# One division per tile, zero rows from ScalarE's queue, contexts read in place

## The chip, the cores and the metric

The kernel runs on one core of a Trainium2 chip. The metric is the device time of one execution in microseconds (us), the median of several runs. Such a time is compared only with runs of the other kernel on the same chip.

## The reference: what is computed

A decoder layer on 1024 tokens (16 sequences of 64) of 256 features, three parts with a residual each:

```python
x = x + attn(layernorm(x))            # a gated scan over 64 tokens, ternary weights
x = x + xattn(layernorm(x), ctx)      # cross attention, this case's part
x = x + ffn(layernorm(x))             # gelu(x @ w0) * (x @ w1) @ w2 in fp8

def xattn(x, c):                      # b = 16 sequences, channels 64, "time" 256
    q, k, v = Wq x + bq, Wk c + bk, Wv c + bv      # 8 heads of 8 channels
    q, k = rope(q), rope(k)
    p = softmax(q k^T / sqrt(8))      # 256 x 256 per head and sequence
    return Wo (p v) + bo
```

The 64 tokens of a sequence are the channels of the cross attention, and the 256 features its positions: for each of 16 sequences and 8 heads a score matrix of 256 by 256.

## The kernel before

The program is written out engine by engine: each engine has its own list of instructions, run in order, and waits on semaphores. All three parts stand one after the other; the cross attention and the way into the feed-forward part are what is touched.

**A tile** is two sequences (128 partitions), so there are 8 tiles, j = 0 to 7. Heads are handled as 4 units u of 4 heads (u // 2 is the half b, u % 2 the group hg). Each tile's scores are made twice: once with queries on the partitions (`scores`, L1584, banks 0 and 1 of PSUM), only so that VectorE can take each row's negated maximum (`maxima`, L1159, 16 reductions of 128x512 in a tile), and once turned, keys on the partitions (`turned`, L1615, banks 2 to 5), where ScalarE takes the exponential (`exps`, L768, 8 in a tile). The turned scores come out with the maximum already subtracted, since one row in four of the query stack `qst` holds the negated maxima and the key stack holds ones against it. These rows have to be zero while `scores` runs, and hold the maxima while `turned` runs.

**SyncE's queue** (SP) builds the stacks by transfers inside SBUF. In a step j it issues in this order: `context(j+3)` (a copy of a context tile into `ctxt`, which `project_qk` reads), `maxima(j,1)`, `value_context(j+1)` (the same context copied into `ctxv`, which `values` reads), `keys(j+2,0)` and `queries(j+2,0)` (three transfers each, L342 and L349, then the zero row, L350), `maxima(j+1,0)` (L356), and `keys` and `queries` of the other half. The keys wait for GpSimd, which multiplies by the rotary tables and splits into two fp16 parts (L479 to L494); GpSimd waits for ScalarE's `rotary` (L659), and that for TensorE's `project_qk` (L1465) at the end of a step.

**TensorE's step j** has eight `turned` blocks, each with four score matmuls of tile j+1 between its own, and after each block half of a unit's weighted values (`weigh`, L1632, into bank 6). The two scores of a block may only be written when VectorE has reduced the two before (only banks 0 and 1 serve them). Bank 7 is shared by everything small; `take` passes it on, each user waiting for the reader of the one before. These are `values` (L1569), `maxima` (transposing the negated maxima, L1646), `divide` (L1656), `back` (L1664) and `output` (L1670).

**The division.** The weighted values of a half b, with the sum of the exponentials as a ninth row of every head, are copied from bank 6 by ScalarE (`weighted`, L774, into `oS[b]`). TensorE turns them by four transposes of 128x128 (L1656), VectorE takes 16 reciprocals a partition (L1166) and multiplies (L1170). This happens twice for a tile: `divide(j,0)` at the end of step j, after `project_qk`, and `divide(j,1)` in the middle of step j+1, between the fourth and the fifth score block there. VectorE's list has the two divisions at the corresponding places, among its reductions.

Of the kernel before, what the change touches and what calls it, by code (L numbers as in the profile page):

```python
# [18 lines left out]
P = 128  # L19
# [17 lines left out]
GRP = 4  # L37
# [31 lines left out]
def decoder(nc, x, ctx, w_in, w_dt, w_x, w_out, chan, norm_w, att_qk, att_w, att_b, rope, ident, w_gate, w_lin, out):  # L69
# [4 lines left out]
    with ExitStack() as es:  # L74
# [83 lines left out]
        rec = sb("rec", [P, 16])  # L158
# [4 lines left out]
        vst = [dtt[:, 2 * i:2 * i + 2].rearrange("p b (k h d) -> p b k h d", k=2, h=HEADS) for i in range(2)]  # L163
        tqk = taps[:, 0:2].rearrange("p n a t -> p n (a t)").rearrange("p n (r t) -> p n r t", r=2)
        rot = [taps[:, 2, 2 * i:2 * i + 2].rearrange("p a t -> p (a t)") for i in range(2)]
        ctxt = [taps[:, 3, 2 * i:2 * i + 2].rearrange("p a t -> p (a t)") for i in range(2)]
        ctxv = xmw[:, 3]
# [92 lines left out]
        ctxv_in = sem("ctxv_in")  # L260
        ctxt_in = [sem(f"ctxt_in{i}") for i in range(2)]
# [42 lines left out]
        def _(sp):  # L304
# [54 lines left out]
            def context(i, c):  # L359
                j, slot = 2 * i + c, c % 2  # L360
                if not (isinstance(j, int) and j < 2):
                    sp.wait_ge(qk_full, j - 1)
                sp.dma_start(ctxt[slot], X[:, bass.ds(j, 1), :].rearrange("p a d -> p (a d)")).then_inc(
                    ctxt_in[slot], 16)

            def value_context(j):
                if not (isinstance(j, int) and j < 1):
                    sp.wait_ge(v_full, j)
                sp.dma_start(ctxv, X[:, bass.ds(j, 1), :].rearrange("p a d -> p (a d)")).then_inc(ctxv_in, 16)
# [13 lines left out]
            def step(i, c, last=9):  # L383
                if last > 3:
                    context(i, c + 3)
                maxima(i, c, 1)
                if last > 1:
                    value_context(2 * i + c + 1)
                if last > 2:
                    keys(i, c + 2, 0)  # L390
                    queries(i, c + 2, 0)
                if last > 1:
                    maxima(i, c + 1, 0)
                if last > 2:
                    keys(i, c + 2, 1)
                    queries(i, c + 2, 1)
# [130 lines left out]
        def _(act):  # L527
# [216 lines left out]
            def values(i, c):  # L744
                j, slot = 2 * i + c, c % 2
                act.wait_ge(v_full, j + 1)
                if isinstance(j, int) and j < 2:
                    act.wait_ge(vpad, 8)
                else:
                    act.wait_ge(pv_ok, 4 * (j - 2) + 4)  # L750
                v = ps[:, 7, :].rearrange("p (k c h d) -> p k c h d", k=4, c=2, h=HEADS)
# [110 lines left out]
        def _(dve):  # L862
# [300 lines left out]
            def divide(j, b):  # L1163
                dve.wait_ge(nm_full, 2 * j + b + 1)
                w = ps[:, 7, :].rearrange("p (n h r) -> p n h r", n=4, h=GRP)
                dve.reciprocal(rec[:].rearrange("p (n h) -> p n h", n=4), w[:, :, :, HD]).then_inc(nm_rec, 1)  # L1166
                dve.wait_ge(nm_rec, 2 * j + b + 1)
                if b == 0 and not (isinstance(j, int) and j < 1):
                    dve.wait_ge(at_full, j)
                dve.tensor_tensor(att.rearrange("p q (b c) -> p (q b) c", b=2)[:, :, 32 * b:32 * b + 32].rearrange(  # L1170
                    "p n (h d) -> p n h d", h=GRP), w[:, :, :, 0:HD],
                                  rec[:].rearrange("p (n h a) -> p n h a", n=4, a=1).to_broadcast([P, 4, GRP, HD]),
                                  ALU.mult).then_inc(nm_read, 1)
# [28 lines left out]
            def step(i, c, last=9):  # L1202

                j = 2 * i + c
                first = isinstance(j, int) and j == 0

                def more(u, pair):
                    if last > 1:
                        maxima(j + 1, u, pair)

                if last > 3:
                    stats(j + 3)
                    dve.wait_ge(n_st, j + 4)
                more(0, 0)
                more(0, 1)
                if last > 3:
                    moments(j + 3)
                more(1, 0)
                if not first:
                    divide(j - 1, 1)  # L1220
                more(1, 1)
                if last == 1:
                    variances(*FSPAN[0])
                more(2, 0)
                more(2, 1)
                more(3, 0)
# [4 lines left out]
                more(3, 1)  # L1231
                divide(j, 0)
# [46 lines left out]
            divide(NT - 1, 1)  # L1279
# [14 lines left out]
        def _(pe):  # L1294
# [155 lines left out]
            def project_qk(i, c):  # L1450
# [9 lines left out]
                pe.wait_ge(ctxt_in[slot], 16 * (i + c // 2 + 1))  # L1460
                for r in range(2):
                    for n in (1, 0):
                        seq = slice(64 * n, 64 * n + 64)
                        for k, src in enumerate((x1n, ctxt[slot])):
                            last = pe.matmul(ps[64 * k:64 * k + 64, p + n, r * D:(r + 1) * D], attqk[seq, k, r],  # L1465
                                             src[seq], start=True, stop=True)
# [97 lines left out]
            def values(i, c):  # L1564
                j, slot = 2 * i + c, c % 2
                take(v_read, j + 1)
                pe.wait_ge(ctxv_in, 16 * (j + 1))
                for k in range(2):
                    last = pe.matmul(ps[:, 7, k * P:(k + 1) * P], ctxv[:, k * P:(k + 1) * P], attw[:, WV],  # L1569
                                     start=True, stop=True)  # L1570
                last.then_inc(v_full, 1)
# [51 lines left out]
            def weigh(i, c, u, k):  # L1623
# [7 lines left out]
                for g in range(GRP):  # L1631
                    last = pe.matmul(ps[32 * g:32 * g + 32, 6, hg * D:(hg + 1) * D],  # L1632
                                     vst[slot][:, hg, k, GRP * b + g, :],
# [16 lines left out]
            def divide(j, b):  # L1650
                take(nm_read, 2 * j + b + 1)
                pe.wait_ge(o_read, 2 * j + b + 1)
                for q in range(2):
                    for hg in range(HG):
                        n = 2 * q + hg
                        last = pe.transpose(ps[:, 7, n * P:(n + 1) * P], oS[b][:, hg * D + q * P:hg * D + (q + 1) * P],  # L1656
                                            identf[:])
                last.then_inc(nm_full, 1)

            def back(j):  # L1660
                take(at_read, j + 1)
                pe.wait_ge(nm_read, 2 * j + 2)
# [22 lines left out]
            def step(i, c, last=9):  # L1685
# [12 lines left out]
                if not first:  # L1698
                    divide(j - 1, 1)
# [18 lines left out]
                divide(j, 0)  # L1718

            step(0, 0)  # L1720
            for i in range(2):
                bank7[0] = (nm_read, 4 * i + 1)
                step(i, 1)
                step(i, 2)
            bank7[0] = (nm_read, 9)
# [53 lines left out]
            divide(NT - 1, 1)  # L1779
# [86 lines left out]
```

## Time and profile before

| what | us |
|---|---|
| median of 3 runs | 298.02 (296.79 to 299.91) |
| the profiled execution | 297.73 |
| its span from first to last instruction | 295.9 |
| TensorE matmul busy | 228.9 |
| VectorE busy | 232.0 |
| ScalarE busy | 197.7 |
| GpSimd busy | 103.6 |

The first part of the layer fills about the first 150 us of the span, the cross attention the stretch from about 150 to 263, the feed-forward part the rest. Matmuls overlap and their ends are modelled, so TensorE's busy time is no measure of how much more it could take; the starts of its instructions are.

### The profile page before, as it was taken

The page shows a single profiled execution, that of the slowest core. Times are in us where ns is not written, and L with a number is a line of the kernel's source. Part 1 is how long each engine was busy: PE and PEld are TensorE (multiplying, and loading weights), DVE is VectorE, ACT ScalarE, POOL GpSimd, SP SyncE. Part 2 cuts the span into 40 slices and gives each one's busy share as a digit, 9 for nine tenths or more (in the row PEclk, how much of TensorE's full clock was granted, in tenths as well). Part 3 has the DMA queues.
Part 4 walks back from the last instruction along what each step waited for, and adds up shares of the span by engine and source line. Part 5 has one row for each costly group of instructions (what it writes and reads, how often), then busy time and mean ns, then how long its engine had stood idle before and what let it go on. Part 6 is the DMA issues. An engine that isn't in the chain of part 4 may idle for free. (4 is left out here: it accounts for less than half of the span.)

```text
span 295.9 us, 5848 instructions
## 1 busy us (share of the span) xinstructions
PE 228.9 (77%) x2090; PEld 122.8 (41%) x2090; DVE 232.0 (78%) x470; ACT 197.7 (67%) x291; POOL 103.6 (35%) x150
## 2 busy tenths in 40 slices
PE   0197467896576856648939999999999989978994
PEld 0153234543345434334222344444444343337993
DVE  4949986988798999985747698989898889445653
ACT  2549035459898997844117698888888878873562
POOL 6972991000050001274644080817263920020000
PEclk9997959999997999775555799999999999999999
DMA  7950000029004100001110111111111110000111
GB/s 224 400 184 1 0 0 2 1 70 355 0 3 144 54 0 20 0 4 47 27 50 20 38 59 39 54 46 54 44 53 44 45 37 21 3 0 2 35 55 53
DMA packets 14899, 16.96 MB, mean 57 GB/s; under 512 B 2569, under 2 KB 12953, under 8 KB 14873
## 3 DMA queue, kind: packets, MB, share of 16 engines
q1 hardware_dynamic: 14872, 16.62, 17.3%
q8 instruction: 16, 0.26, 0.4%
q14 instruction: 11, 0.08, 0.1%
HBM read 10.17 MB, written 1.05 MB: 38 GB/s over the span
## 5 line engine op out<-in xcount | busy, mean ns | idle before, releaser
L1159 DVE TENSOR_REDUCE mx<-ps 128x2 f16<-128x512 f32 x128 | 82.2, 686 | 13.4 <-PE ps L1584 11.5
L1584 PE MATMUL ps<-xpp 32*128 32x256 f16 x256 | 43.3, 302 | 4.5 <-DVE mx L1159 3.2
L768 ACT ACTIVATE xc<-ps 128x1024 f32<-128x1024 f32 x32 | 32.6, 1019 | 11.7 <-PE ps L1615 11.6
L479 POOL TENSOR_TENSOR taps<-taps,ropet 128x512 f32<-128x512 f32 x16 | 21.0, 1315 | 52.9 <-ACT taps L659 52.9
L1615 PE MATMUL ps<-xpp 32*128 32x256 f16 x256 | 27.2, 288 | 4.7 <-DMA xpp<-xpp 4.6
L1338 PE MATMUL ps<-W,xq 128*128 128x512 bf16 x96 | 23.9, 392 | 4.4 <-DVE dtt L977 2.8
L1632 PE MATMUL ps<-xc,dtt 128*32 128x256 f32 x256 | 22.2, 421 | 1.0 <-ACT cc L774 0.6
L1584 PEld LDWEIGHTS ps<-xpp 32*128 32x128 f16 x256 | 12.4, 95 | 19.3 <-DVE mx L1159 16.8
L768 ACT ACTIVATE pp<-ps 128x1024 f32<-128x1024 f32 x16 | 16.3, 1025 | 4.4 <-PE ps L1615 4.4
L768 ACT ACTIVATE al<-ps 128x1024 f32<-128x1024 f32 x16 | 16.2, 1014 | 3.0 <-PE ps L1615 2.8
L1270 DVE TENSOR_TENSOR uu<-ps,uu 128x1024 fp8e4<-128x1024 f32 x8 | 9.8, 1224 | 9.3 <-ACT uu L835 6.6
L1615 PEld LDWEIGHTS ps<-xpp 32*128 32x128 f16 x256 | 8.4, 93 | 20.2 <-issue 7.2
L1425 PE MATMUL ps<-xpp,taps 128*128 128x512 f32 x32 | 16.1, 649 | 0.0
L1748 PE MATMUL ps<-bb,w8g 128*128 128x128 fp8e4 x256 | 15.8, 219 | 0.0
L464 POOL TENSOR_TENSOR nrs<-nve,nhalf 128x1 f32<-128x1 f32 x8 | 4.9, 607 | 30.8 <-DVE nve L1062 30.8
L1338 PEld LDWEIGHTS ps<-W,xq 128*128 128x128 bf16 x96 | 9.0, 100 | 15.8 <-DVE dtt L977 4.1
L1748 PEld LDWEIGHTS ps<-bb,w8g 128*128 128x128 fp8e4 x256 | 15.1, 98 | 0.1
L835 ACT ACTIVATE uu<-ps 128x1024 bf16<-128x1024 f32 x8 | 8.2, 1024 | 9.5 <-PE ps L1748 9.5
L1300 PE MATMUL ps<-asum,ones 128*128 128x1 f32 x8 | 1.9, 301 | 15.9 <-ACT W L539 15.9
L471 POOL MEMSET xpp<- 4x512 f16 x1 | 0.5, 514 | 38.9 <-DVE al L1011 38.9
L659 ACT ACTIVATE taps<-ps,attb 128x512 f32<-128x512 f32 x16 | 10.1, 683 | 6.0 <-PE ps L1465 6.0
L761 ACT ACTIVATE xpp<-ps 4x512 f16<-4x512 f16 x16 | 9.1, 571 | 7.3 <-PE ps L1646 7.3
(173 smaller groups left out, 568.5 us busy)
## 6 DMA issues: line engine op xcount, KB each, us to landing
xpp<-xpp SPq DMA_DIRECT2D x96, 32.0 KB, 1.9
W<-w_x SPq DMA_DIRECT2D x1, 2048.0 KB, 12.3
W<-w_gate SPq DMA_DIRECT2D x1, 2048.0 KB, 7.6
X<-x_in SPq DMA_DIRECT2D x2, 512.0 KB, 4.5
W<-w_dt SPq DMA_DIRECT2D x1, 1024.0 KB, 7.7
W<-w_lin SPq DMA_DIRECT2D x1, 1024.0 KB, 10.1
X<-ctx_in SPq DMA_DIRECT2D x1, 1024.0 KB, 5.5
taps<-X SPq DMA_DIRECT2D x8, 128.0 KB, 2.0
```

What stands on the lines that cost most here:

```text
L479: pool.tensor_tensor(tqk[:, n], tqk[:, n], ropet[:], ALU.mult).then_inc(qk_add[n], 1)
L659: act.activation(tqk[:, :, r], ps[:, p:p + 2, r * D:(r + 1) * D], ACT.Identity, bias=attb[:, r:r + 1]).then_inc(qk_read, 1)
L761: act.activation(mT[b], ps[0:GRP, 7, 0:D].bitcast(F16), ACT.Copy).then_inc(mt_read, 1)
L768: act.activation(pt[2 * u + q], ps[:, p:p + 2, :], ACT.Exp).then_inc(e_ok, 1)
L1159: dve.tensor_reduce(mx[b][:, hg, :, 2 * pair + e], ps[:, e, :].rearrange("p (q k) -> p q k", q=2), AX, ALU.max, negate=True).then_inc(s_re ...
L1270: dve.tensor_tensor(a8[c % 2], ps[:, up:up + 2, :].rearrange("p a (h t) -> p (a h) t", t=P), gl[c % 2], ALU.mult, saturate=False).then_inc ...
L1338: last = pe.matmul(ps[:, bank + i, :], xq[:, g // 2, k, t * P:(t + 1) * P], w3(first, k, n, slice(c0, c0 + INNER)), start=k == 0, stop=k = ...
L1425: last = pe.matmul(ps[:, CONV[h] + ct % 2, :], taps[:, ct, k], xpp[:, h, ct, :, k:k + T], start=k == 0, stop=k == 3)
L1584: yield pe.matmul(ps[:, g % 2, q * D:(q + 1) * D], qst[slot][head, b, hg, q * P:(q + 1) * P], kst[slot][head, b, hg, :], start=True, stop= ...
L1615: last = pe.matmul(ps[:, p + g % 2, k * D:(k + 1) * D], kst[slot][head, b, hg, k * P:(k + 1) * P], qst[slot][head, b, hg, :], start=True, ...
L1632: last = pe.matmul(ps[32 * g:32 * g + 32, 6, hg * D:(hg + 1) * D], vst[slot][:, hg, k, GRP * b + g, :], pt[2 * u + g // 2][:, g % 2, k * D ...
L1748: last = pe.matmul(ps[:, bank + t // 4, (t % 4) * P:(t % 4 + 1) * P], w8g[:, side, k, t * P:(t + 1) * P], x3T[c % 2][:, k], start=k == 0, ...
```

## The change

Three edits, all in the cross attention.

- The zero rows for tiles 2 to 7 leave SP's `queries` and are issued from ScalarE's queue (`zero_rows`): for half 0 after the fourth `exps` of a step, for half 1 after the last one, ahead of `rotary`. Tiles 0 and 1 keep them on SP.
- `project_qk` and `values` read the contexts where they lie (`X[:, j]`), and the 16 copies into `ctxt` and `ctxv` go, with their semaphores.
- There is one `divide(j)` a tile, at the place in step j+1 where `divide(j,1)` stood; the one at the end of a step goes. The groups of heads are laid out anew, so that each copy `oS[o]` holds both halves; instead of four transposes there are eight matmuls in float32 against 36 columns picked from the identity (nine rows of each of four heads). VectorE takes 32 reciprocals and multiplies 256 columns at once. ScalarE's copy of the values becomes one of 256 columns instead of two of 128.

```diff
@@ SP
-                sp.dma_start(qst[slot][3::32, b], zo[0:GRP, 0, :].rearrange("p (h t) -> p h t", h=HG)).then_inc(
-                    st_in[slot][b], 16)
+                if j < 2:
+                    sp.dma_start(qst[slot][3::32, b], zo[0:GRP, 0, :].rearrange("p (h t) -> p h t", h=HG)).then_inc(
+                        st_in[slot][b], 16)
...
-            context(0, 0)
-            value_context(0)
-            context(0, 1)
-            context(0, 2)
...
             def step(i, c, last=9):
-                if last > 3:
-                    context(i, c + 3)
                 maxima(i, c, 1)
-                if last > 1:
-                    value_context(2 * i + c + 1)
@@ ScalarE
-                for b in range(2):
-                    last = act.activation(vst[slot][:, b, :, :, 0:HD], v[:, 0:2, b], ACT.Copy)
-                last.then_inc(v_read, 1)
+                act.activation(vst[slot].rearrange("p k b h d -> p (k b h) d")[:, :, 0:HD],
+                               ps[:, 7, 0:D].rearrange("p (n d) -> p n d", d=HD), ACT.Copy).then_inc(v_read, 1)
...
-                    act.wait_ge(nm_full, 2 * (j - 1) + b + 1)
+                    act.wait_ge(nm_full, j)
...
+            def zero_rows(j, b):
+                act.wait_ge(t_full, 8 * (j - 2) + 4 * b + 4)
+                act.dma_start(qst[j % 2][3::32, b], zo[0:GRP, 0, :].rearrange("p (h t) -> p h t", h=HG)).then_inc(
+                    st_in[j % 2][b], 16)
...
                 exps(j, 1, 1)
                 exps(j, 1, 0)
+                if last > 2:
+                    zero_rows(j + 2, 0)
...
                 exps(j, 3, 1)
                 exps(j, 3, 0)
+                if last > 2:
+                    zero_rows(j + 2, 1)
@@ VectorE
+            def divide(j):
+                dve.wait_ge(nm_full, j + 1)
+                w = ps[:, 7, 0:8 * GRP * (HD + 1)].rearrange("p (n r) -> p n r", r=HD + 1)
+                dve.reciprocal(rec[:], w[:, :, HD]).then_inc(nm_rec, 1)
+                dve.wait_ge(nm_rec, j + 1)
+                if j:
+                    dve.wait_ge(at_full, j)
+                dve.tensor_tensor(att.rearrange("p q (n d) -> p (q n) d", d=HD), w[:, :, 0:HD],
+                                  rec[:].rearrange("p (n a) -> p n a", a=1).to_broadcast([P, 32, HD]),
+                                  ALU.mult).then_inc(nm_read, 1)
@@ TensorE
-                for q in range(2):
-                    for hg in range(HG):
-                        n = 2 * q + hg
-                        last = pe.transpose(ps[:, 7, n * P:(n + 1) * P], oS[b][:, hg * D + q * P:hg * D + (q + 1) * P],
-                                            identf[:])
+            def divide(j):
+                take(nm_read, j + 1)
+                pe.wait_ge(o_read, 2 * j + 2)
+                pick = identf[:].rearrange("p (g r) -> p g r", g=GRP)[:, :, 0:HD + 1]
+                for o in range(2):
+                    for q in range(2):
+                        for b in range(2):
+                            n = (4 * q + 2 * b + o) * GRP * (HD + 1)
+                            last = pe.matmul(ps[:, 7, n:n + GRP * (HD + 1)], oS[o][:, b * D + q * P:b * D + (q + 1) * P],
+                                             pick, start=True, stop=True)
                 last.then_inc(nm_full, 1)
...
-                    divide(j - 1, 1)
+                    divide(j - 1)
...
                 if last > 3:
                     project_qk(i, c + 3)
-                divide(j, 0)
```

TensorE's list around the end of a step, before: the last matmul of `project_qk`, the four transposes of `divide(j,0)`, the first `turned` block of the next step with its scores, `weigh`, `values`.

```order
L1465 MATMUL ps<-taps,attqk 64x256
L1656 MATMUL ps<-identf,cc 128x128 x4
L1615 MATMUL ps<-xpp 128x256 x2
L1584 MATMUL ps<-xpp 128x256
L1615 MATMUL ps<-xpp 128x256 x2
L1584 MATMUL ps<-xpp 128x256 x3
L1632 MATMUL ps<-al,dtt 32x256 x4
L1569 MATMUL ps<-attw,xmw 128x128 x2
```

The same place after the change, with the new line numbers (L1451 is `project_qk`, L1600 `turned`, L1569 now the scores, L1617 `weigh`, L1554 `values`):

```order
L1451 MATMUL ps<-X,attqk 64x256
L1600 MATMUL ps<-xpp 128x256 x2
L1569 MATMUL ps<-xpp 128x256
L1600 MATMUL ps<-xpp 128x256 x2
L1569 MATMUL ps<-xpp 128x256 x3
L1617 MATMUL ps<-al,dtt 32x256 x4
L1554 MATMUL ps<-attw,X 128x128 x2
```

The four transposes are gone, and the next step's first block stands right behind `project_qk`.

TensorE's list in the middle of a step, before: `maxima`, the third `turned` block with its scores, `weigh`, the four transposes of `divide(j-1,1)`, the next block.

```order
L1646 MATMUL ps<-identh,mx 4x128 x4
L1615 MATMUL ps<-xpp 128x256 x2
L1584 MATMUL ps<-xpp 128x256
L1615 MATMUL ps<-xpp 128x256 x2
L1584 MATMUL ps<-xpp 128x256 x3
L1632 MATMUL ps<-xc,dtt 32x256 x4
L1656 MATMUL ps<-identf,cc 128x128 x4
```

The same place after, with `divide(j-1)` as L1643:

```order
L1631 MATMUL ps<-identh,mx 4x128 x4
L1600 MATMUL ps<-xpp 128x256 x2
L1569 MATMUL ps<-xpp 128x256
L1600 MATMUL ps<-xpp 128x256 x2
L1569 MATMUL ps<-xpp 128x256 x3
L1617 MATMUL ps<-xc,dtt 32x256 x4
L1643 MATMUL ps<-identf,cc 128x36 x8
```

Four transposes have become eight matmuls of 36 columns with a stationary operand of 128x128 each.

ScalarE's list over the second half of a step, before: `exps`, `back`, two `exps`, `weighted`, `maxima`, two `exps`, `rotary`.

```order
L768 ACTIVATE xc<-ps 128x1024 x2
L780 ACTIVATE cc<-ps 128x256
L768 ACTIVATE pp<-ps 128x1024 x2
L774 ACTIVATE cc<-ps 128x512
L761 ACTIVATE xpp<-ps 4x512
L768 ACTIVATE al<-ps 128x1024 x2
L659 ACTIVATE taps<-ps,attb 128x2x256 x2
```

And after, where L763 is the new transfer of a zero row:

```order
L743 ACTIVATE xc<-ps 128x1024 x2
L763 DMA xpp<-xpp 4x512
L755 ACTIVATE cc<-ps 128x256
L743 ACTIVATE pp<-ps 128x1024 x2
L749 ACTIVATE cc<-ps 128x512
L736 ACTIVATE xpp<-ps 4x512
L743 ACTIVATE al<-ps 128x1024 x2
L763 DMA xpp<-xpp 4x512
L636 ACTIVATE taps<-ps,attb 128x2x256 x2
```

One issue stands ahead of `back`, the other ahead of `rotary`.

## Rows read from the trace of the kernel before

**Rows 1.** The page, part 1: busy us (share of the span), number of instructions.

```profile
PE 228.9 (77%) x2090; PEld 122.8 (41%) x2090; DVE 232.0 (78%) x470; ACT 197.7 (67%) x291; POOL 103.6 (35%) x150
```

**Rows 2.** Stretch: its us, busy PE, PEld, DVE, ACT, POOL; clock; cut at tile starts.

```profile
169.69:183.70 14.01, 13.49 (x170) 5.92 (x170) 12.43 (x25) 11.97 (x18) 6.63 (x9) 1.00 0.17 48
...
211.76:225.59 13.83, 13.35 (x168) 5.94 (x169) 12.40 (x25) 11.75 (x18) 6.63 (x9) 1.00 0.18 50
225.59:239.06 13.47, 12.45 (x154) 5.39 (x154) 12.09 (x23) 11.27 (x17) 11.49 (x10) 1.00 0.17 44
239.06:251.74 12.68, 12.46 (x153) 5.40 (x154) 10.88 (x19) 10.59 (x15) 0.00 (x0) 1.00 0.10 28
```

**Rows 3.** Timeline of VectorE, tile 4: start, us, instruction, idle before it.

```profile
209.66 1.28 DVE L1159 TENSOR_REDUCE mx<-ps 128x2 f16<-128x512 f32 x2
211.71 0.26 DVE L1166 RECIPROCAL rec<-ps 128x16 f32<-128x16 f32 x1 [0.77 <-PE ps L1656]
...
216.99 0.26 DVE L1166 RECIPROCAL rec<-ps 128x16 f32<-128x16 f32 x1
217.28 0.29 DVE L1170 TENSOR_TENSOR cc<-ps,rec 128x128 f32<-128x128 f32 x1
217.49 3.98 DVE L1159 TENSOR_REDUCE mx<-ps 128x2 f16<-128x512 f32 x6
```

**Rows 4.** Timelines of TensorE's weight loads at the end of steps 5 and 3.

```profile
237.60 0.42 PEld L1656 LDWEIGHTS ps<-identf,cc 128*128 128x128 f32 x4 [0.41 <-DVE R L1178]
239.05 0.09 PEld L1615 LDWEIGHTS ps<-xpp 32*128 32x128 f16 x2 [1.04 <-DMA xpp<-xpp]
...
211.01 0.42 PEld L1656 LDWEIGHTS ps<-identf,cc 128*128 128x128 f32 x4 [0.39 <-issue]
211.76 0.10 PEld L1615 LDWEIGHTS ps<-xpp 32*128 32x128 f16 x2 [0.33 <-DMA xpp<-xpp]
```

**Rows 5.** Timeline of SP's queue in step 3.

```profile
205.67 1.91 SPq L342 DMA_DIRECT2D xpp<-xpp  x3
...
209.53 0.53 SPq L350 DMA_DIRECT2D xpp<-xpp  x1
210.10 0.52 SPq L356 DMA_DIRECT2D xpp<-xpp  x1
```

**Rows 6.** Timelines of TensorE around the mid-step division, steps 1, 4 and 5.

```profile
174.38 0.66 PE L1656 MATMUL ps<-identf,cc 128*128 128x128 f32 x4
...
216.29 0.66 PE L1656 MATMUL ps<-identf,cc 128*128 128x128 f32 x4
216.88 0.28 PE L1615 MATMUL ps<-xpp 32*128 32x256 f16 x2
...
229.37 0.64 PE L1632 MATMUL ps<-xc,dtt 128*32 128x256 f32 x8
229.94 0.66 PE L1656 MATMUL ps<-identf,cc 128*128 128x128 f32 x4
```

**Rows 7.** Timelines of weight loads in float32: two for a one-column matmul, four of `values`.

```profile
26.19 0.19 PEld L1300 LDWEIGHTS ps<-asum,ones 128*128 128x128 f32 x1 [2.80 <-issue]
...
26.30 0.27 PEld L1300 LDWEIGHTS ps<-asum,ones 128*128 128x128 f32 x1
...
198.98 0.52 PEld L1569 LDWEIGHTS ps<-attw,xmw 128*128 128x128 f32 x4 [0.41 <-issue]
```

**Rows 8.** Timeline of ScalarE: `rotary` of step 3, and from `rotary` to `weighted` in tile 5.

```profile
211.15 1.27 ACT L659 ACTIVATE taps<-ps,attb 128x512 f32<-128x512 f32 x2 [0.61 <-PE ps L1465]
...
225.11 1.27 ACT L659 ACTIVATE taps<-ps,attb 128x512 f32<-128x512 f32 x2 [0.61 <-PE ps L1465]
...
228.59 0.60 ACT L774 ACTIVATE cc<-ps 128x512 f32<-128x512 f32 x1
```

**Rows 9.** Timeline of TensorE on the way into the feed-forward part.

```profile
265.48 0.60 PE L1656 MATMUL ps<-identf,cc 128*128 128x128 f32 x4
266.21 0.41 PE L1742 MATMUL ps<-identf,bb 128*128 128x128 f32 x2
```

More of the change, by code:

```diff
@@ L162, in decoder @@
                                                                               spare(al, 1)]
-        vst = [dtt[:, 2 * i:2 * i + 2].rearrange("p b (k h d) -> p b k h d", k=2, h=HEADS) for i in range(2)]
+        vst = [dtt[:, 2 * i:2 * i + 2].rearrange("p k (b h d) -> p k b h d", b=2, h=HEADS) for i in range(2)]
         tqk = taps[:, 0:2].rearrange("p n a t -> p n (a t)").rearrange("p n (r t) -> p n r t", r=2)
         rot = [taps[:, 2, 2 * i:2 * i + 2].rearrange("p a t -> p (a t)") for i in range(2)]
-        ctxt = [taps[:, 3, 2 * i:2 * i + 2].rearrange("p a t -> p (a t)") for i in range(2)]
-        ctxv = xmw[:, 3]
         x1n = xmw[:, 2]
@@ L259, in decoder @@
         ctx_in = sem("ctx_in")
-        ctxv_in = sem("ctxv_in")
-        ctxt_in = [sem(f"ctxt_in{i}") for i in range(2)]
         n_st, n_ag, n_ve, n_rs = sem("n_st"), sem("n_ag"), sem("n_ve"), sem("n_rs")
@@ L357, in maxima @@
                     m_in[slot][b], 16)
[L359 to L369, printed above, removed]
             sp.wait_ge(ctx_in, 16)
             sp.wait_ge(cv_full, sum(PE_CT))
-            context(0, 0)
-            value_context(0)
-            context(0, 1)
-            context(0, 2)
             for c in range(2):
@@ L1161, in maxima @@
                                       negate=True).then_inc(s_read, 1)
[L1163 to L1168, printed above, removed]
+            def divide(j):
[4 more added lines that the diff above has]
+                if j:
                     dve.wait_ge(at_full, j)
-                dve.tensor_tensor(att.rearrange("p q (b c) -> p (q b) c", b=2)[:, :, 32 * b:32 * b + 32].rearrange(
-                    "p n (h d) -> p n h d", h=GRP), w[:, :, :, 0:HD],
-                                  rec[:].rearrange("p (n h a) -> p n h a", n=4, a=1).to_broadcast([P, 4, GRP, HD]),
+                dve.tensor_tensor(att.rearrange("p q (n d) -> p (q n) d", d=HD), w[:, :, 0:HD],
+                                  rec[:].rearrange("p (n a) -> p n a", a=1).to_broadcast([P, 32, HD]),
                                   ALU.mult).then_inc(nm_read, 1)
@@ L1205, in step @@
                 first = isinstance(j, int) and j == 0
-                def more(u, pair):
-                    if last > 1:
-                        maxima(j + 1, u, pair)
                 if last > 3:
@@ L1213, in step @@
                     dve.wait_ge(n_st, j + 4)
-                more(0, 0)
-                more(0, 1)
+                if last > 1:
+                    maxima(j + 1, 0, 0)
+                if last > 1:
+                    maxima(j + 1, 0, 1)
                 if last > 3:
                     moments(j + 3)
-                more(1, 0)
+                if last > 1:
+                    maxima(j + 1, 1, 0)
                 if not first:
-                    divide(j - 1, 1)
-                more(1, 1)
+                    divide(j - 1)
+                if last > 1:
+                    maxima(j + 1, 1, 1)
                 if last == 1:
                     variances(*FSPAN[0])
-                more(2, 0)
-                more(2, 1)
-                more(3, 0)
+                if last > 1:
+                    maxima(j + 1, 2, 0)
+                if last > 1:
+                    maxima(j + 1, 2, 1)
+                if last > 1:
+                    maxima(j + 1, 3, 0)
                 if last > 3:
@@ L1230, in step @@
                     residual(j - 1)
-                more(3, 1)
-                divide(j, 0)
+                if last > 1:
+                    maxima(j + 1, 3, 1)
             step(0, 0)
@@ L1278, in _ @@
                 normalise3(j, j)
-            divide(NT - 1, 1)
+            divide(NT - 1)
             feed(0, 0)
@@ L1463, in project_qk @@
                         seq = slice(64 * n, 64 * n + 64)
-                        for k, src in enumerate((x1n, ctxt[slot])):
+                        for k, src in enumerate((x1n, X[:, j])):
                             last = pe.matmul(ps[64 * k:64 * k + 64, p + n, r * D:(r + 1) * D], attqk[seq, k, r],
@@ L1566, in values @@
                 take(v_read, j + 1)
-                pe.wait_ge(ctxv_in, 16 * (j + 1))
                 for k in range(2):
-                    last = pe.matmul(ps[:, 7, k * P:(k + 1) * P], ctxv[:, k * P:(k + 1) * P], attw[:, WV],
+                    last = pe.matmul(ps[:, 7, k * P:(k + 1) * P], X[:, j, k * P:(k + 1) * P], attw[:, WV],
                                      start=True, stop=True)
@@ L1661, in back @@
                 take(at_read, j + 1)
-                pe.wait_ge(nm_read, 2 * j + 2)
+                pe.wait_ge(nm_read, j + 1)
                 for q in range(2):
@@ L1698, in step @@
                 if not first:
-                    divide(j - 1, 1)
+                    divide(j - 1)
                 turned(i, c, 1, 0, last > 1)
@@ L1778, in _ @@
             turn_x3(0, 0)
-            divide(NT - 1, 1)
+            divide(NT - 1)
             turn_x3(1, 1)
```

13 lines of the change are left out of this document (3 added, 10 removed).

## The prediction

> **What bounds the kernel now.** I read the busy times first, then the busy time by tile, then around one tile the timelines of VectorE, TensorE, SP and ScalarE. The page's totals say little: three engines are busy for 67 to 78% of the span [rows 1]. By stretch it is clearer [rows 2]. From tile 1 on a tile takes 13.98 us in the mean (169.69 to 225.59 is four tiles), at a granted clock of 1.00 (2.4 GHz), and in each of them TensorE, VectorE and ScalarE are busy for 12 us or more. None has room for much, and they run in lock step: two banks hold the scores, so TensorE can write the next two only when VectorE has reduced the last two. Such a tile is bound by the order of its events, and I go by starts.
>
> Three places matter. **The end of a step.** VectorE's last reductions end at 210.94, and it waits 0.77 us for the transposes of the first division; reciprocal and product take it to the next piece 0.50 us later (216.99 to 217.49 is the same pair) [rows 3]. On TensorE the four transposes start at 211.01 and the next tile at 211.76, released by the transfer of the maxima; in step 5 the transposes end and TensorE stands still for that transfer until 239.05 [rows 4]. **The transfer of the maxima** is issued at 210.10 and the tile starts 1.66 us later; the issue stands behind keys, queries and a zero row of 0.57 us (209.53 to 210.10), begun at 205.67, when GpSimd was done [rows 5]. So the transposes and SP's queue end almost together, and neither edit alone would gain. **The middle of a step.** Four transposes start at 216.29, the next block at 216.88, 0.59 us later [rows 6], and VectorE's reciprocal at 216.99 [rows 3], 0.70 us after the first transpose.
>
> **The change, part by part.**
>
> *The division at the end of a step goes.* TensorE saves 0.59 us by the transposes alone, 0.75 with the wait behind them [rows 4, 6]; I take 0.65 in tiles 0 to 4. In step 5 it is 237.60 to 239.05, 1.45 us. In step 6 I take 0.60, and in step 7 nothing, since there the exponentials set the pace. What is late next is the maxima's transfer: without the zero row it may come 0.57 us earlier, 13.87 us after the start of `rotary` instead of 14.44 (211.15 to 225.59) [rows 2, 8], and `rotary` starts 0.14 us after TensorE is through with `project_qk` (211.01 to 211.15) [rows 4, 8]. The next tile is then released at 14.01 us at the earliest; that binds only if the rest of a tile is shorter.
>
> *The division in the middle becomes one of eight matmuls.* In float32 a matmul is two instructions with a weight load each: `values` has two matmuls a tile and four loads [rows 7]. So there are 16 loads of 128x128 where there were four. The trace of before has no matmul of 36 columns with such weights. The nearest rows: two loads for a matmul of one column start 0.11 us apart (26.19, 26.30), though no column is there to wait for; and four loads of `values` take 0.52 us, with 0.19 for one that is (0.52 - 0.19) / 3 = 0.11 apart [rows 7]. I take 0.108, so 16 x 0.108 = 1.73 us instead of 4 x 0.109 = 0.44 (the 0.59 of four transposes less some 0.15 to the next block): **+1.29 us**. The low bound is the columns alone: 128 columns in 0.109 give 0.03 for 36, 16 x 0.03 = 0.49, so +0.05. The high bound is load and columns one after the other, 16 x 0.138 = 2.21, so +1.77. The one-column row is nearest, since there the load alone can set the pace.
>
> The Trainium skill, "TensorE: Matmul & The Clock Gate", section "Packing small matmuls — row/col tiling" (The mechanism), says that a load overlaps with running matmuls only where the row groups differ; by that the high bound would hold, and the sum would be 3.8 us more. The rows of `values` speak against it: load and 128 columns would be about 0.22 apart there, and they are 0.11.
>
> Nothing hides these 1.29 us. Behind them on TensorE stands the block whose scores VectorE needs next; VectorE stands in its own division and has nothing else. On VectorE one pair replaces two, with a product of 256 columns: 512 columns reduce in 0.64, 128 multiply in 0.29 [rows 3], so 128 more cost about 0.13, and 16 more reciprocals 0.02. So the reductions behind it start **0.15 us** later again: 1.44 in all, in tiles 1 to 6. From there to `project_qk` they run back to back (3.98 us for six [rows 3]), so little can be won back.
>
> *ScalarE's order.* With the end of the step shorter, the tile starts right behind `project_qk`, but `rotary` still stands ahead of its first `exps`. From `rotary` to the end of `weighted` it is 4.08 us (225.11 to 229.19) [rows 8], less 0.07 for one copy instead of two; then 0.04 to wake TensorE, 0.57 for `weigh` (229.37 to 229.94) [rows 6], and 0.14 from the tile's start to `rotary`: the division can start 4.76 us into a tile. Before it did at 4.69 in tile 1, 4.53 in tile 4 and 4.35 in tile 5 [rows 2, 6]. So +0.15 in tiles 1 to 4 and +0.41 in tile 5.
>
> *Zero rows on ScalarE's queue.* No issue from ScalarE is in the trace; SP's takes 0.53 us [rows 5]. Bounds: nothing, if it runs beside the exponential before it, and 0.6 each. Both places have cover: ahead of `rotary` ScalarE waits 0.61 us for TensorE [rows 8], ahead of `back` there are the pauses of the blocks behind. Queued behind it are `back` and `rotary`, and through `rotary` GpSimd and SP. The wait in it is met when it is reached, since the exponentials before it waited for more. I take 0; without the cover it is up to 0.6 per tile.
>
> *Contexts in place.* 16 transfers less, and no one waited for them: SP's issues of them fall in its own waits. TensorE reads the same shape from another tile. 0.
>
> *The way into the feed-forward part.* `divide(7)` starts 0.2 us earlier, as ScalarE's copy and no longer a normalised tile sets it, and takes 1.29 us more ahead of L1742 (265.48 to 266.21 before [rows 9]); the expansion, the output of tile 7 and its residual follow: +1.0.
>
> **The sum.** Tile 0: -0.6. Tiles 1 to 4: 4 x (-0.65 + 1.44 + 0.15) = +3.8. Tile 5: -1.45 + 1.44 + 0.41 = +0.4. Tile 6: -0.60 + 1.44 = +0.8. Tile 7: +1.3. Behind it: +1.0. Together +6.7 on the profiled 297.73: 304.4. The median is 0.3 above that execution, so I say **304.5**.
>
> **Rivals.**
>
> *The loads are nearly free (not slower).* If the price goes by the columns, at +0.05 instead of +1.29, a tile would fall to 13.98 - 0.65 + 0.20 + 0.15 = 13.68, but then the transfer of the maxima (14.01 after the tile's start, at every second tile) holds it at (14.01 + 13.68) / 2 = 13.84. That is -0.6 for four tiles, -0.6 in tile 0, -0.4 in tile 6: 296.2. It decides from a load price under about 0.05 us, where the sum passes zero. For it: 36 columns are few. Against it: rows 7. The page named above, in "Back-to-back issue gap", puts matmuls of 1 to 64 columns at about 60 cycles, 25 ns; by that this rival would hold. The two one-column loads, 0.11 apart, disagree with 25 ns.
>
> *ScalarE's issues are not covered.* If one holds ScalarE for 1.1 us, twice SP's, `rotary` is about 0.4 late in five tiles, and the division behind it: 306.5. For it: ScalarE sets the middle of the tile by my count. Against it: 0.61 us of cover.
>
> *Part of it is absorbed.* If the division can start at 4.4 as in tile 5, and TensorE's waits for VectorE in the later blocks take up some of the rest, a tile loses 0.4 instead of 0.94: 300.5.
>
> **How the numbers follow.** My forecast (302 to 307) has 0.62, absorbed (299.5 to 302) 0.14, ScalarE's issues or serial loads (306 to 308.5) 0.10, free loads (294 to 299) 0.14. The range, 298.5 to 308, leaves out most of the free loads and little else. What this measurement can tell from no change is about 1%, so 295 to 301: faster has 0.05, the same 0.17 (the rest of the free loads, and half of absorbed), slower 0.78.
>
> **What would show it.** In the trace of after: 16 loads of the new division 0.11 apart, from its first to the next block about 1.9 us; VectorE idle over 1 us ahead of its one reciprocal; no wait for the maxima's transfer at a tile's start; tiles of 14.9 us; ScalarE's pauses ahead of `rotary` no shorter than an issue. I am wrong if the loads come 0.05 apart, or if the tiles are shorter than 14.0.

## The result, and the profile after

The changed kernel takes 308.88 us (median of four runs, 308.45 to 310.72) against 297.85 for the kernel before beside it (296.79 to 299.91): a ratio of 1.0401, 95% interval 1.0321 to 1.0481. The ratio is taken over all runs in the fast state, two more of the changed kernel among them (310.36 and 313.05 us), and so is not the quotient of these medians, 1.037. I had said 304.5, at most 308.0. The direction came as forecast, and so did the price of the weight loads; the loss is 11.0 us where I had 6.5.

The page of after, part 1, which answers to [rows 1]:

```profile
PE 237.8 (78%) x2154; PEld 131.0 (43%) x2154; DVE 229.5 (75%) x454; ACT 196.2 (64%) x283; POOL 103.2 (34%) x150
```

VectorE and ScalarE have less to do, TensorE 8.9 us more, and the span is 306.7 us instead of 295.9. Where it grew is best read from one mid-step division to the next, since each tile has one in both kernels. Stretches of before, cut at these divisions (us, busy PE, PEld, DVE, ACT, POOL, granted clock, DMA share, GB/s):

```profile
174.38:188.35 13.97, 13.45 (x172) 6.02 (x169) 12.43 (x26) 11.90 (x18) 6.63 (x10) 1.00 0.16 42
...
216.29:229.94 13.65, 13.43 (x172) 5.91 (x169) 12.00 (x23) 11.85 (x18) 6.32 (x10) 1.00 0.18 49
229.94:243.50 13.56, 12.54 (x157) 5.41 (x153) 11.62 (x22) 10.60 (x16) 8.26 (x6) 1.00 0.16 42
243.50:255.90 12.40, 11.66 (x145) 5.07 (x141) 8.17 (x16) 10.52 (x16) 0.00 (x0) 1.00 0.04 13
255.90:265.48 9.58, 8.05 (x95) 3.37 (x91) 5.54 (x23) 8.19 (x10) 1.98 (x2) 1.00 0.01 2
```

The same stretches of after:

```profile
173.12:188.01 14.89, 14.29 (x180) 6.82 (x177) 12.51 (x24) 11.55 (x17) 6.48 (x10) 1.00 0.12 30
188.01:204.81 16.80, 16.47 (x180) 7.34 (x177) 12.11 (x24) 11.62 (x17) 6.62 (x10) 0.80 0.10 25
204.81:220.50 15.69, 15.06 (x180) 6.91 (x176) 12.01 (x24) 11.62 (x17) 6.62 (x10) 0.89 0.11 28
220.50:235.40 14.90, 14.30 (x181) 6.80 (x177) 11.68 (x21) 11.62 (x17) 6.63 (x10) 1.00 0.11 29
235.40:250.54 15.14, 14.36 (x164) 6.56 (x160) 11.03 (x20) 10.71 (x15) 8.55 (x7) 0.89 0.11 29
250.54:264.19 13.65, 12.62 (x153) 6.11 (x149) 7.79 (x14) 10.47 (x15) 0.00 (x0) 1.00 0.01 2
264.19:275.13 10.94, 8.98 (x102) 4.36 (x99) 5.32 (x21) 8.43 (x11) 1.98 (x2) 1.00 0.01 2
```

Where the clock is 1.00, a stretch is 0.92 us longer than its counterpart at first (14.89 against 13.97). In three stretches the clock column says 0.80 or 0.89, and these are 0.8 to 1.9 us longer still. Before has 1.00 in all seven.

The division itself, TensorE's weight loads and VectorE in after (start, us, instruction, idle before it):

```profile
204.81 1.86 PEld L1643 LDWEIGHTS ps<-identf,cc 128*128 128x128 f32 x16 [0.41 <-ACT xpp L736]
206.74 0.10 PEld L1600 LDWEIGHTS ps<-xpp 32*128 32x128 f16 x2
```

```profile
222.51 0.36 DVE L1150 RECIPROCAL rec<-ps 128x32 f32<-128x32 f32 x1 [1.89 <-PE ps L1643]
222.91 0.42 DVE L1154 TENSOR_TENSOR cc<-ps,rec 128x256 f32<-128x256 f32 x1
223.25 1.28 DVE L1143 TENSOR_REDUCE mx<-ps 128x2 f16<-128x512 f32 x2
```

Sixteen loads, and 1.93 us from the first to the next block, where [rows 6] had 0.59. VectorE stands 1.89 us ahead of its one reciprocal and takes 0.74 for the pair. Now stretches around three divisions of after, with the clock (third column from the end):

```profile
190.19:196.43 6.24, 6.24 (x56) 1.91 (x56) 4.56 (x8) 3.73 (x5) 1.59 (x3) 0.50 0.11 29
...
204.81:206.74 1.93, 1.93 (x20) 1.86 (x17) 0.13 (x1) 0.65 (x1) 1.90 (x3) 0.97 0.04 11
206.74:210.30 3.56, 3.56 (x35) 0.98 (x35) 2.60 (x6) 2.13 (x3) 1.80 (x3) 0.54 0.04 10
210.30:215.85 5.55, 5.25 (x75) 2.23 (x72) 5.13 (x11) 4.31 (x6) 0.00 (x0) 1.00 0.14 37
235.40:237.31 1.91, 1.91 (x22) 1.87 (x19) 0.08 (x1) 0.65 (x1) 1.83 (x3) 1.00 0.01 2
237.38:241.00 3.62, 3.62 (x37) 0.97 (x38) 2.73 (x6) 2.27 (x3) 3.45 (x4) 0.53 0.10 25
```

During the divisions at 204.81 and 235.40 the clock is still full (0.97 and 1.00); ahead of the longest fall it drops just before the division ends (0.86 from 188.01 to 190.19). Right behind them it is at 0.53 to 0.54, that is almost all of the time at the lower level, 1.2 GHz, for some 3.6 us (behind the earlier division at 0.50 for 6.2), and then full again. All through the division before the fall TensorE is busy (1.93 of 1.93 us), with little but loads. The divisions without a fall behind them look the same (1.91 of 1.91 us busy from 220.50 to 222.41). My sum has no term for this.

### The profile page after: what moved, and what is told of

Same layout as the page of the kernel before. It is cut to its first block and busy times, and to the rows that moved or that the text cites. A ratio compares the mean times of both kernels' runs of the same rounds, so it can differ in the third digit from the quotient of the medians.

```text
span 306.7 us, 5920 instructions
## 1 busy us (share of the span) xinstructions
PE 237.8 (78%) x2154; PEld 131.0 (43%) x2154; DVE 229.5 (75%) x454; ACT 196.2 (64%) x283; POOL 103.2 (34%) x150
## 5 line engine op out<-in xcount | busy, mean ns | idle before, releaser
L1569 PE MATMUL ps<-xpp 32*128 32x256 f16 x256 | 44.2, 313 | 4.2 <-DVE mx L1143 3.4
L1600 PE MATMUL ps<-xpp 32*128 32x256 f16 x256 | 28.2, 297 | 4.1 <-DMA xpp<-xpp 4.1
L1617 PE MATMUL ps<-xc,dtt 128*32 128x256 f32 x256 | 24.1, 454 | 1.9 <-ACT cc L749 1.9
L1569 PEld LDWEIGHTS ps<-xpp 32*128 32x128 f16 x256 | 12.2, 96 | 19.0 <-DVE mx L1143 16.2
L1150 DVE RECIPROCAL rec<-ps 128x32 f32<-128x32 f32 x8 | 2.9, 357 | 20.1 <-PE ps L1643 20.1
L1600 PEld LDWEIGHTS ps<-xpp 32*128 32x128 f16 x256 | 8.1, 94 | 21.0 <-issue 10.0
L1643 PEld LDWEIGHTS ps<-identf,cc 128*128 128x128 f32 x128 | 15.1, 194 | 3.7 <-ACT xpp L736 2.9
L1643 PE MATMUL ps<-identf,cc 128*128 128x36 f32 x128 | 16.1, 283 | 0.6 <-ACT cc L749 0.6
L1318 PE MATMUL ps<-identf,xt 128*128 128x128 f32 x32 | 6.0, 326 | 11.5 <-ACT xt L557 11.5
L500 POOL TENSOR_TENSOR frs<-fve,nhalf 128x1 f32<-128x1 f32 (+1 forms) x3 | 2.6, 876 | 35.9 <-DVE fve L1183 35.9
```

The source lines that it names most:

```text
L1569: yield pe.matmul(ps[:, g % 2, q * D:(q + 1) * D], qst[slot][head, b, hg, q * P:(q + 1) * P], kst[slot][head, b, hg, :], start=True, stop= ...
L1600: last = pe.matmul(ps[:, p + g % 2, k * D:(k + 1) * D], kst[slot][head, b, hg, k * P:(k + 1) * P], qst[slot][head, b, hg, :], start=True, ...
L1643: last = pe.matmul(ps[:, 7, n:n + GRP * (HD + 1)], oS[o][:, b * D + q * P:b * D + (q + 1) * P], pick, start=True, stop=True)
```

## The experiments

Twelve runs. Times of before beside them were 298.43, 298.10 and 297.83 (medians of the three groups); each ratio is to the runs of before in its group, with its 95% interval.

**Is it the division alone?** The first run leaves the two other edits in and takes the division back, the second has the division only.

```diff
-                    divide(j - 1)
+                    divide(j - 1, 1)
...
+                divide(j, 0)
```

> The change without its division: zero rows on ScalarE's queue and contexts in place, but two divisions of four transposes a tile as before. Theory (the one division alone makes the loss; TensorE's clock falls right behind it): 297 (295.5 to 298.5), granted clock 0.90 or more, no stretch at the lower level behind a division. Rival (the zero rows or the contexts cost part of it, by a pause of ScalarE or by TensorE's reading of the contexts): 300 or more.

Measured: 298.25, ratio 0.9993 (0.9958 to 1.0027). Zero rows and contexts together cost or bring at most 0.4%.

> The kernel before with the one division a tile and nothing else; zero rows and context copies stay on SP. Theory (the division makes the whole loss): 308.5 (307 to 310), with stretches at the lower clock behind a division in two or three tiles. Rival (the loss needs the other two edits, or SP's queue is late in a tile that starts earlier): under 305, or over 311.

Measured: 307.43, ratio 1.0281 (1.0231 to 1.0331). The division is the loss, and in the profiled execution the clock fell behind two of them (tiles with 0.89 and 0.72). That an issue on ScalarE costs nothing is to be seen in after, too, on ScalarE around the first zero row of a step:

```profile
237.94 1.02 ACT L743 ACTIVATE xc<-ps 128x1024 f32<-128x1024 f32 x1 [1.89 <-PE ps L1600]
237.95 0.52 ACTq L763 DMA_DIRECT2D xpp<-xpp  x1
```

The issue (ACTq) runs beside the exponential ahead of it, as my lower bound had it.

**What makes the clock fall?** The same sixteen loads, but 128 columns behind each:

```diff
-ps[:, 7, n:n + GRP * (HD + 1)], oS[o][...], pick,
+ps[:, 7, n:n + P], oS[o][...], wide[:],
```

`wide` holds the 36 picked columns side by side and 92 others. The eight matmuls are put in another order, so that each overwrites what those 92 gave in the one before.

> The changed kernel, but each of the eight matmuls of the division moves 128 columns instead of 36 (the 36 picked ones and 92 of the identity, whose results the next matmul overwrites; output unchanged). 16 loads of 128 columns stay, which set the pace at 0.11 each, so the division itself stays at 1.8 to 1.9 us. Theory (the clock falls because TensorE does little but loads in the division): no fall behind it, tiles of 14.9 us, 305 (304 to 306). Rival (it falls because TensorE stands behind the division, waiting for VectorE): falls as with 36 columns, 309 (308 to 310).

Measured: 307.29, ratio 1.0313 (1.0266 to 1.0361). Its tiles have full clock and take 14.97 us, near the 14.9 of the theory; the time is 307 and not 305 all the same, so the sum lacked something besides the clock. Hence both kernels once more, side by side.

> The changed kernel once more, beside the other three of this group on one chip, as their reference. Theory (behind the 36-column division the clock falls in some tiles of every execution): 308.9 (308 to 310.5), 1.5 or more above the kernel with 128 columns, at a lower granted clock. Rival (the falls come by chance in any kernel, and 308.9 against 307.3 was chance): within 0.5 of it.

Measured: 307.88, ratio 1.0308 (1.0268 to 1.0348).

> The division with 128 moved columns again: 307.3 (306.8 to 308). Theory: granted clock 0.90 to 0.915, tiles 1 to 4 of 14.97 without a stretch at the lower level. Rival as in the run beside it: falls here too, 308.5 or more.

Measured: 307.45, ratio 1.0309 (1.0279 to 1.0340). The wide kernel did as expected. The changed one came 1.0 below its theory: the two are 0.4 apart, not 1.5, and by the time alone that is the rival, falls by chance in any kernel. The rows say otherwise. First stretches of the changed kernel in this second execution, then of the wide one, again from division to division:

```profile
174.61:189.51 14.90, 14.30 (x181) 6.83 (x177) 12.48 (x24) 11.62 (x17) 6.63 (x10) 1.00 0.12 30
...
234.22:248.60 14.38, 13.61 (x164) 6.50 (x161) 11.14 (x20) 10.71 (x15) 8.54 (x7) 1.00 0.12 31
248.60:263.12 14.52, 13.46 (x153) 6.29 (x149) 7.69 (x14) 10.47 (x15) 0.00 (x0) 0.88 0.01 3
```

```profile
189.23:204.20 14.97, 14.59 (x180) 6.97 (x177) 11.88 (x24) 11.62 (x17) 6.62 (x10) 1.00 0.11 29
...
234.14:248.60 14.46, 13.46 (x164) 6.50 (x160) 11.14 (x20) 10.71 (x15) 8.55 (x7) 1.00 0.12 31
```

This time the changed kernel lost the clock behind one division instead of three. The wide one has 1.00 in all seven stretches, and each is 0.05 to 0.08 longer than the changed kernel's at full clock, which is the price of 92 more columns in each of eight matmuls (two instructions each). Without falls the changed kernel would so be, by estimate, at some 307.4 - 8 x 0.08 = 306.8: the falls cost about 1 us in this group's median, and 2.1 in the first one's.

VectorE's stand ahead of the reciprocal is in the wide kernel what it is in after, 1.96 and 1.89 us. TensorE's first wait behind the division, ahead of `back`, is the same too (the second row is of after, the third of the wide kernel, both at full clock):

```profile
221.26 0.36 DVE L1154 RECIPROCAL rec<-ps 128x32 f32<-128x32 f32 x1 [1.96 <-PE ps L1646]
253.49 0.20 PEld L1651 LDWEIGHTS ps<-identf,cc 128*128 128x128 f32 x2 [0.55 <-DVE cc L1154]
192.25 0.20 PEld L1654 LDWEIGHTS ps<-identf,cc 128*128 128x128 f32 x2 [0.55 <-DVE cc L1158]
```

So it is not this stand that drops the clock here. To be surer I doubled the division in both forms (the second pass writes the same again).

```diff
+                for again in range(2):
                     for o in range(2):
...
```

> The changed kernel with the eight matmuls of each division issued twice, one set behind the other (the second writes the same again; output unchanged). Theory (all loads of the division lie on the path that sets the end, at 0.108 us each): 16 more loads in 8 divisions are 8 x 1.73 = 13.8 more, 322.7, and the clock falls at least as often: 322 to 327. Rival (part of a longer division is taken up by the later waits of TensorE): under 319.

Measured: 335.80, ratio 1.1286 (1.1227 to 1.1344).

> The division with 128 moved columns issued twice. Theory: 307.3 + 8 x 1.73 = 321.1 (320 to 322), granted clock 0.90 or more, and 2 or more under the doubled division of 36 columns, which loses clock. Rival (the clock has to do with the stand behind the division and not with the columns): the two doubled kernels within 1 of each other.

Measured: 321.47, ratio 1.0774 (1.0733 to 1.0816). With 128 columns the doubling costs 321.47 - 307.45 = 14.0 us, 0.110 per load over 128 loads, 0.2 above the expectation; all of it lies on the path. The doubled kernel of 36 columns is 14.3 us above the doubled wide one, and above the 322 to 327 that I had expected: the clock costs more than I thought. The clock by 40 slices of the span, in tenths, for the doubled division of 36 columns and then of 128:

```profile
PEclk9997789999979996555597979859797979676999
```

```profile
PEclk9999579998979997755559999999999999999999
```

The low slices up to the middle belong to the first part of the layer and stand in both. In the second half one form drops behind division after division, the other never. The 32 loads of a division take 3.65 us in both. What differs is what TensorE moves between them: 36 columns, picked nine by nine out of the identity, or 128 side by side, and the order of the matmuls. That it is the number of columns and not their layout or the order is likely, but was not tried apart.

**Are eight loads cheaper than sixteen?** The copies `oS` and the identity in fp16 (so the weighted values and the sums are rounded to fp16 ahead of the division):

```diff
-        oS = [cc[:, 0], cc[:, 1]]
+        oS = [cc[:, i].bitcast(F16)[:, 0:2 * D] for i in range(2)]
...
-                pick = identf[:]...
+                pick = identh[:]...
```

> The changed kernel, but the copy that the division reads is in fp16, and so is the identity that it picks from: eight loads instead of sixteen, the same 36 columns. Theory (the loads are the price, 0.108 us each): the division takes 0.9 us instead of 1.9, tiles of 14.0 us at full clock, and with a shorter stretch of loads the clock falls less: 298 (296 to 301). Rival (the price lies in the eight matmuls or in VectorE's wait, not in the loads): division over 1.5 us, 306 to 309.

Measured: 297.15, ratio 0.9948 (0.9914 to 0.9982). In a later group again:

> The division picked in fp16 once more, as the reference of this group and for its profile: 297.2 (296 to 298); division of eight loads 0.03 apart, tiles 1 to 4 of 13.9 in the mean, starts of tiles waiting for the maxima's transfer.

Measured: 296.02, ratio 0.9937 (0.9910 to 0.9964). Weight loads of this kernel, its division and the start of a tile:

```profile
188.09 0.27 PEld L1643 LDWEIGHTS ps<-identh,cc 128*128 128x128 f16 x8 [0.41 <-ACT xpp L736]
```

```profile
183.73 0.09 PEld L1600 LDWEIGHTS ps<-xpp 32*128 32x128 f16 x2 [1.24 <-DMA xpp<-xpp]
```

The loads start 0.025 us apart ((0.27 - 0.095) / 7, one load being 0.095), where I had expected 0.108 in fp16 too; those in float32 were (1.86 - 0.19) / 15 = 0.11 apart. The Trainium skill, "TensorE: Matmul & The Clock Gate", section "Weight-path perf modes — Fast Weight Load (FWL) and DoubleRow", says that a full stationary operand of 128 columns is loaded in a faster mode unless it is in FP32; these rows agree, over four to one here. It is the low price that my rival of free loads supposed, but by the type of the operand and not by the columns: I gave that rival 296.2, with the maxima's transfer as what holds the tile, and the 1.24 us ahead of `turned` are that wait.

**What holds that kernel?** The transfer of the maxima moved to ScalarE's queue:

```diff
                 exps(j, 3, 1)
+                if last > 1:
+                    send_maxima(i, c + 1)
                 exps(j, 3, 0)
```

> The division picked in fp16 (eight loads), and the transfer of the maxima for the next tile's first half issued from ScalarE's queue, behind the first exponential of unit 3, instead of behind keys and queries on SP. Theory (with a short division it is SP's queue that sets the tile: the maxima's issue stands behind 3.7 us of keys and queries): no wait for a transfer at a tile's start over 0.5 us, 1 to 3 us under the fp16 division alone: 295 (293.5 to 296.5). Rival (the chain from ScalarE's rotary step through GpSimd and SP to the next scores sets the tile at about 13.9 us anyway): 297.

Measured: 296.23, ratio 0.9938 (0.9907 to 0.9969). That is 0.2 above the fp16 division beside it, where the theory had 1 to 3 under: no gain, as the rival had it, though below its 297. No wait for a transfer at a tile's start is over 0.4 us any more, and TensorE stands at the next instruction, the first scores of a tile:

```profile
198.33 0.09 PEld L1574 LDWEIGHTS ps<-xpp 32*128 32x128 f16 x1 [1.34 <-issue]
```

By the program these scores wait for the tile's keys, queries and zero row, the end of the chain through GpSimd and SP, and for VectorE, which stood idle then. Which of their transfers, or whether the zero row, comes last there, the profile doesn't name. The longest of these stands, 2.0 us, is at the start of tile 6, and the clock falls right behind it (0.87 in the tile's stretch, 1.00 in the five before it):

```profile
225.01:239.36 14.35, 12.04 (x159) 4.98 (x156) 11.40 (x19) 11.63 (x16) 11.48 (x10) 1.00 0.14 35
239.36:252.42 13.06, 12.84 (x151) 5.27 (x152) 10.51 (x18) 10.18 (x14) 0.00 (x0) 0.87 0.05 14
```

So the division of 36 columns is not the only occasion for a fall in these kernels.

**Is merging worth anything?** Two divisions a tile, but from fp16 copies and with the other two edits:

> Two divisions a tile as before, but from fp16 copies (four loads and four matmuls of 128 columns each, in fp16); zero rows on ScalarE and contexts in place. Theory (the merging was never worth much, the loads' price is): within 1 of the merged fp16 division, 297 (296 to 298). Rival (one division a tile saves the end of a step, 0.6 us in six tiles, once its loads are cheap): 298 or more, as the kernel before.

Measured: 297.21, ratio 0.9964 (0.9933 to 0.9996), 1.2 above the merged form of the same group, a little more than the theory's 1 and less than the rival's 298; the intervals overlap, so what merging brings, if anything, is about 1 us.

**Where did step 5's gain go?** The wide kernel with the maxima's transfer on ScalarE's queue, in a single execution:

> The division of 128 columns in float32 with the maxima's transfer issued from ScalarE's queue. For the tile whose gain I had put too high (step 5). Theory (TensorE still waits there for the maxima's transfer, which stands behind queries on SP): the wait at that tile's start falls from 0.88 us to about 0.4, and tile 5 from 14.42 to 14.0; the time about 0.5 lower, 306.8. Rival (the transfer's own latency sets it): tile 5 stays at 14.4.

Measured: 308.14, and one run can't show a difference of 0.5; its rows can be read. The end of step 5 in the wide kernel (its second execution), then in this one: VectorE's last reductions of the step, the start of the next tile on TensorE, its second block.

```profile
243.03 1.28 DVE L1147 TENSOR_REDUCE mx<-ps 128x2 f16<-128x512 f32 x2
...
244.01 0.09 PEld L1604 LDWEIGHTS ps<-xpp 32*128 32x128 f16 x2 [1.00 <-DMA xpp<-xpp]
...
245.90 0.09 PEld L1604 LDWEIGHTS ps<-xpp 32*128 32x128 f16 x2
```

```profile
244.52 2.60 DVE L1152 TENSOR_REDUCE mx<-ps 128x2 f16<-128x512 f32 x4
...
245.01 0.10 PEld L1609 LDWEIGHTS ps<-xpp 32*128 32x128 f16 x2 [0.50 <-DMA xpp<-xpp]
...
245.85 0.11 PEld L1578 LDWEIGHTS ps<-xpp 32*128 32x128 f16 x2 [0.41 <-DVE mx L1152]
...
247.38 0.09 PEld L1609 LDWEIGHTS ps<-xpp 32*128 32x128 f16 x2
```

And before:

```profile
237.20 1.28 DVE L1159 TENSOR_REDUCE mx<-ps 128x2 f16<-128x512 f32 x2
...
240.79 0.09 PEld L1615 LDWEIGHTS ps<-xpp 32*128 32x128 f16 x2
```

The wait falls from 1.00 to 0.50 and tile 5 from 14.42 and 14.53 (the two wide executions) to 14.03, as the theory had it. But tile 6 rises from 13.98 and 13.87 to 14.37, and the two together are 28.40 in all three: TensorE starts earlier and waits for VectorE in the first block instead. From VectorE's last two reductions to the second block it is 1.59 us in the wide kernel (244.31 to 245.90) and 1.56 with the transfer moved (the first two of the four, 244.52 + 1.30, to 247.38); before it was 2.31 (238.48 to 240.79). So about 0.7 us was gained at this place, with the transfer moved or not.

## Why the prediction was wrong, step by step

The table compares the sum's own terms with what the changed kernel took at full clock, from division to division, in us over the kernel before (the first five and the way to the end from its second execution, the sixth and seventh from the one shown first):

| from, to | terms of the sum | forecast | measured |
|---|---|---|---|
| divisions 1 to 4 | -0.65 + 1.44 + 0.15, three times | +0.94 each | +0.93, +0.94, +0.93 |
| 4 to 5 | the same with tile 5's 0.41 | +1.20 | +1.25 |
| 5 to 6 | -1.45 + 1.44 | -0.01 | +0.82 |
| 6 to 7 | -0.60 + 1.44 | +0.84 | +1.25 |
| 7 to 8 | tile 7 | +1.30 | +1.36 |
| 8 to the end | the way into the feed-forward part | +1.00 | +1.12 |

- **Right: the price of the loads in float32**, 0.108 forecast, 0.11 measured in the division and in its doubling. The 1.44 of the division was 1.55: VectorE's reductions go on 2.75 us after the first matmul of the division (220.50 to 223.25), before it was 1.20 after the first transpose (216.29 to 217.49 [rows 3, 6]). Most of the missing 0.11 is VectorE's pair, 0.74 instead of 0.50 us where I had 0.15 more. The Trainium skill, "TensorE: Matmul & The Clock Gate", "Packing small matmuls — row/col tiling" (The mechanism), lists loads as overlapping with running matmuls only where the row groups differ, though it also has loads into a background weight buffer pulled ahead. By the first alone, 92 more columns in 16 instructions would have added, by estimate, 16 x 0.109 x 92 / 128 = 1.25 us to a division. They added 0.05 to 0.08: for these full-size loads the trace speaks against the first.
- **Right: the end of a step in tiles 1 to 4 (1.55 - 0.93 = 0.62, forecast 0.65), the zero rows and the contexts at nothing, the way into the feed-forward part.** The intervals at full clock take 14.9, as I had the tiles.
- **Right in the sum by luck: ScalarE's order**, +0.15 in tiles 1 to 4. I had the division start 4.76 us into a tile; it starts at 4.65 (215.85 to 220.50 in after), and before it did at 4.65, 4.68 and 4.53 in tiles 2 to 4. So the term was 0.13 or less. The 0.94 came out as 0.93 because the division had about as much too little.
- **Wrong: "In step 5 it is 237.60 to 239.05, 1.45 us."** Over the interval the saving is 1.45 - 0.83 = 0.62, no more than in the other tiles. TensorE's stand for the maxima's transfer [rows 4] lay beside VectorE's last reductions, and the next tile's first block needs the banks that these free; the last experiment, one execution, shows it. In the changed kernel's second execution, tile 6 starts earlier, still after a wait of 0.64 us for this transfer where I expected none, and gives it back: its division starts 4.94 us into the tile (243.66 to 248.60) instead of 4.44 (239.06 to 243.50).
- **Too small: tile 6**, by 0.41. The larger part lies at the start of tile 7: from a tile's start to its division it is 4.43 instead of 4.16 (259.76 to 264.19, 251.74 to 255.90), the 0.27 of ScalarE's order that I had counted up to tile 5 only.
- **Missing: TensorE's clock behind the division.** The forecast took the tiles' clock of 1.00 [rows 2] for the new division too and gave a fall no term. It is the largest part of the miss: in the profiled execution the three stretches with falls are 1.88, 0.80 and 0.76 longer than at full clock (16.80 to 14.92, 15.69 to 14.89, 15.14 to 14.38), 3.44 us, of 4.1 by which the span grew more than forecast. Without falls the median would be at some 306.8, inside the range, though it would also be without the 1.4 of the terms that were mis-sized; by how much it missed is partly chance, as the same kernel took 307.88 in the second group. I named the columns only as a lower bound of the price and never asked what a division of loads with few columns does to the clock.
- **Slips that decide nothing.** 304.4 and 0.3 make 304.7, not 304.5. The rival of absorption, with 0.4 instead of 0.94 in tiles 1 to 4, comes to 302.3; 300.5 needs a like loss taken off the other tiles. ScalarE is busy for 11.75 us in tile 4 [rows 2], not 12 or more.

The table's measured column sums to 8.6, the forecast's to 7.2. With the 3.44, and with the first division 1.26 earlier (I had 0.45; in tile 0 the clock is 0.73 in the mean instead of 0.61, and in the second execution this division came 0.23 later than before, so that this part is chance), it is 8.6 + 3.4 - 1.3 = 10.8, the span's growth from 295.9 to 306.7.

## What to carry to other kernels

Before merging small matmuls, count weight loads by type: eight matmuls in float32 cost sixteen loads of 0.11 us where fp16 costs eight of 0.025, and here this decided between a loss of 3 to 4% and a gain of about 0.6%. A wait of one engine is worth removing only by as much as the engine that it works in step with is ahead at that moment, so read that engine's last end beside it. And where loads take the place of columns on TensorE, allow for the clock.

## What the runs showed of the hardware

The clock fell to its lower level behind a stretch in which TensorE did not stand, but moved 36 columns per load of 128x128; with 128 columns per load and the same loads it did not, from the first division to the last, in any of four profiled executions (one with the division doubled, one with the maxima's transfer moved). How often it falls differs between executions of one kernel: behind three divisions in one, behind one in another, at 0.8 us for a fall of 3.6 us and 1.9 for one of 6.2. Why one division is followed by a fall and the next, which looks the same, is not, no run here shows. A fall also came behind a stand of TensorE of 2.0 us, in a kernel whose division takes 0.3. An issue of a transfer from ScalarE's queue, 0.50 to 0.52 us, ran beside the activation ahead of it and held nothing up.
